# Exact widths and a contiguous row of sums in a causal attention block

## What was changed

The last key block's columns are no longer filled up to 256: the scores matmuls take exactly the keys that a query tile sees, the transpose of a tile of zeros that filled up the fourth block is gone, and copies and value matmuls of that block start at the column of its one query tile. The row of sums is written to DRAM token by token, so that what is spread back lies tile by tile, and VectorE, ScalarE and GpSimd read and write it contiguously. The order tables of all five engines are made anew; of them only the beginnings of TensorE's and VectorE's are shown.

```diff
 PE_ORDER = order("""
-T0.0 T0.1 PV7.7< S1.1 qkv6 S1.2 PV0.0 T0.2 T0.3 S1.3 qkv7 PV0.1 S2.0 PV0.2 T1.0 T1.1 S2.1 S2.2 PV0.3 out4< S2.3
+T0.0 T0.1 S1.3 qkv6 qkv7 PV0.0 T0.2 T0.3 S2.0 out4< PV0.1 PV0.2 PV0.3 S2.1 T1.0 T1.1 S2.2 out5< turn4 T1.2 PV1.0
...
 DVE_ORDER = order("""
-S1.2 qkv6 stats6 S1.3 scale5 T0.2 rope4 nbias6 T0.3 S2.0 qkv7 stats7 T1.0 S2.1 T1.1 a0 S2.2 out4< S2.3 scale6
+stats7 S2.0 qkv7 T0.2 nbias6 T0.3 out4< scale5 nbias7 S2.1 T1.0 S2.2 a0 scale6 T1.1 out5< rope5 turn4 S2.3
...
-        zeros = hide[:, 0:2 * P].bitcast(F32)
...
         def first_col(u, j):
 
             r = j - QT * (u // REP)
-            return min(max(r, 0), 2) * P
+            return max(r, 0) * P
...
         def sums_row(u):
 
-            return lb[:, u % 2, :].rearrange("p (n t) -> p t n", t=QT)
+            return by_tile(lb[:, u % 2, :])
...
-                    sp.dma_start(l_rows[u].rearrange("(p t) -> p t", t=QT), linv[:, u % 2, :]).then_inc(l_out, 16)
+                    with nc.allow_non_contiguous_dma(reason="rows of sums, token by token"):
+                        sp.dma_start(l_rows[u].rearrange("(t p) -> p t", p=P), linv[:, u % 2, :]).then_inc(l_out, 16)
...
-                    wide = cols(t, u) if cols(t, u) % 512 == 384 else -(-cols(t, u) // 256) * 256
+                    wide = cols(t, u)
...
-                        seen = j <= QT * (u // REP) + t
-                        src = weights(u, t, j * P, (j + 1) * P) if seen else zeros
-                        last = pe.transpose(t_ps[:, k % 2, t * P:(t + 1) * P], src, ident[:, :])
+                        last = pe.transpose(t_ps[:, k % 2, t * P:(t + 1) * P], weights(u, t, j * P, (j + 1) * P), ident[:, :])
```

More of the change, by code:

```diff
@@ L609 @@
-PV5.4 T5.6 T5.7 PV5.5 S7.0 S7.1 PV5.6 T6.0 T6.1 PV5.7 out3 T6.2 PV6.0 PV6.1 S7.2 turn2> T6.3 T6.4 PV6.2 S7.3
-T6.5 PV6.3 T6.6 S0.0> PV6.4 PV6.5 T6.7 T7.0 PV6.6 S0.1> PV6.7 T7.1 T7.2 turn3> PV7.0 PV7.1 T7.3 PV7.2 S0.2> T7.4
-T7.5 S0.3> PV7.3 PV7.4 T7.6 T7.7 qkv4> qkv5> PV7.5 PV7.6 S1.0>
+T0.0 T0.1 S1.3 qkv6 qkv7 PV0.0 T0.2 T0.3 S2.0 out4< PV0.1 PV0.2 PV0.3 S2.1 T1.0 T1.1 S2.2 out5< turn4 T1.2 PV1.0
+S2.3 out6< S3.0 T1.3 turn5 PV1.1 S3.1 PV1.2 T2.0 out7< S3.2 PV1.3 S3.3 T2.1 turn6 T2.2 qkv0> PV2.0 S4.0 PV2.1
@@ new lines @@
+T2.3 turn7 T3.0 PV2.2 PV2.3 S4.1 S4.2 T3.1 T3.2 qkv1> S4.3 PV3.0 S5.0 T3.3 PV3.1 S5.1 PV3.2 PV3.3 T4.0 T4.1
+qkv2> S5.2 PV4.0 T4.2 T4.3 qkv3> PV4.1 S5.3 PV4.2 T4.4 T4.5 S6.0 PV4.3 PV4.4 T4.6 T4.7 PV4.5 S6.1 PV4.6 PV4.7
+S6.2 T5.0 T5.1 out0 PV5.0 T5.2 turn0> T5.3 S6.3 out1 PV5.1 PV5.2 turn1> T5.4 T5.5 PV5.3 out2 PV5.4 T5.6 T5.7
+PV5.5 S7.0 PV5.6 S7.1 PV5.7 T6.0 T6.1 out3 T6.2 turn2> PV6.0 S7.2 PV6.1 turn3> T6.3 T6.4 PV6.2 S7.3 PV6.3 T6.5
+T6.6 PV6.4 S0.0> S0.1> T6.7 PV6.5 PV6.6 T7.0 T7.1 S0.2> PV6.7 S0.3> T7.2 PV7.0 PV7.1 T7.3 T7.4 PV7.2 S1.0> S1.1>
@@ L612 @@
+T7.5 PV7.3 PV7.4 T7.6 T7.7 PV7.5 qkv4> qkv5> S1.2> PV7.6 PV7.7
 """)
 ACT_ORDER = order("""
[L616 to L619, removed]
@@ L620 @@
-turn2> T6.3 T6.4 S7.1 S7.2 T6.5 T6.6 S7.3 T6.7 T7.0 a5 T7.1 T7.2 turn3> T7.3 S0.0> T7.4 T7.5 S0.1> S0.2> T7.6
-T7.7 a6 qkv4> S0.3>
+norm6 S2.0 T1.1 S2.1 T1.2 S2.2 turn4 norm7 S2.3 T1.3 turn5 S3.0 T2.0 a0 T2.1 turn6 S3.1 S3.2 T2.2 S3.3 qkv0>
+T2.3 turn7 a1 T3.0 T3.1 S4.0 S4.1 qkv1> T3.2 S4.2 T3.3 S4.3 T4.0 norm0> T4.1 S5.0 a2 qkv2> norm1> a3 T4.2 T4.3
+S5.1 qkv3> norm2> T4.4 T4.5 S5.2 T4.6 T4.7 S5.3 S6.0 T5.0 T5.1 T5.2 turn0> T5.3 S6.1 S6.2 norm3> S6.3 T5.4 T5.5
+turn1> T5.6 T5.7 T6.0 S7.0 T6.1 S7.1 a4 T6.2 turn2> turn3> T6.3 T6.4 S7.2 T6.5 T6.6 S7.3 T6.7 T7.0 a5 T7.1 T7.2
@@ L622 @@
+S0.0> T7.3 T7.4 T7.5 S0.1> S0.2> qkv4> T7.6 S0.3> T7.7 S1.0> a6 qkv5> norm4> T0.0> a7 T0.1> qkv6> S1.1> S1.2>
+qkv7> T0.2> norm5> T0.3> S1.3> T1.0>
 """)
 DVE_ORDER = order("""
-S1.2 qkv6 stats6 S1.3 scale5 T0.2 rope4 nbias6 T0.3 S2.0 qkv7 stats7 T1.0 S2.1 T1.1 a0 S2.2 out4< S2.3 scale6
-rope5 T1.2 S3.0 turn4 nbias7 out5< S3.1 S3.2 T1.3 T2.0 S3.3 rope6 out6< scale7 turn5 T2.1 a1 turn6 rope7 T2.2
-qkv0> S4.0 T2.3 turn7 T3.0 S4.1 S4.2 stats0> a2 S4.3 T3.1 nbias0> qkv1> T3.2 out7< S5.0 T3.3 T4.0 stats1>
@@ new lines @@
+scale7 S3.0 T1.2 out6< T1.3 turn5 S3.1 rope6 T2.0 S3.2 S3.3 a1 T2.1 turn6 rope7 T2.2 qkv0> S4.0 T2.3 turn7 T3.0
+S4.1 stats0> S4.2 a2 out7< nbias0> qkv1> T3.1 S4.3 T3.2 T3.3 S5.0 S5.1 stats1> a3 scale0> T4.0 nbias1> T4.1
+qkv2> S5.2 stats2> scale1> rope0> nbias2> T4.2 T4.3 qkv3> stats3> T4.4 T4.5 S5.3 S6.0 T4.6 T4.7 scale2> S6.1
+rope1> T5.0 a4 S6.2 T5.1 out0 T5.2 T5.3 S6.3 nbias3> turn0> out1 scale3> T5.4 T5.5 rope2> turn1> T5.6 T5.7 out2
+S7.0 S7.1 a5 T6.0 rope3> T6.1 turn2> T6.2 S7.2 turn3> T6.3 T6.4 S7.3 T6.5 T6.6 T6.7 S0.0> S0.1> T7.0 a6 T7.1
@@ L634 @@
+S0.2> T7.2 S0.3> T7.3 T7.4 T7.5 S1.0> out3 S1.1> T7.6 stats4> qkv4> T7.7 S1.2> qkv5> nbias4> stats5> scale4> a7
+S1.3> T0.0> T0.1> nbias5> qkv6> stats6> rope4>
 """)
 POOL_ORDER = order("""
-a7< shift5 stats7 sums1 shift6 sums2 shift7 a0 sums3 a1 stats0> sums4 shift0> stats1> a2 stats2> a3 stats3>
-sums5 shift1> shift2> sums6 a4 shift3> sums7 a5 a6 stats4> sums0> stats5> shift4> stats6>
+stats5 shift4 a7< stats6 stats7 shift5 sums1 shift6 sums2 shift7 a0 sums3 stats0> a1 stats1> shift0> stats2>
@@ L640 @@
+sums4 a2 shift1> a3 stats3> shift2> sums5 sums6 shift3> a4 sums7 a5 sums0> stats4> a6
 """)
 SP_ORDER = order("""
-w5> spread1 x1> store5< row2 wo0 x2> spread2 row3 load7< spread3 store6< wo1 wo2 x3> store7< wo3 load0 row4
-load1 spread4 row5 store0 x4> load2 spread5 store1 store2 load3 x5> row6 spread6 row7 spread7 load4 store3 x6>
-load5 row0> x7> spread0> x0>> w0>> w1>> w2>> row1> store4 w3>> load6 w4>>
+wo0 store5< spread2 row3 load7< wo1 x2> store6< spread3 x3> store7< row4 wo2 wo3 spread4 load0 load1 row5 store0
@@ L647 @@
+load2 spread5 store1 row6 load3 spread6 x4> store2 x5> load4 row7 spread7 store3 x6> row0> x7> load5 x0>>
+spread0> w0>> w1>> store4 w2>> load6 w3>> row1> w4>> w5>> spread1> row2> x1>>
 """)
```

## The computation

```python
qkv = jnp.einsum('bsh,oh->bso', x, w_qkv)
...
q = _layernorm(q, qn_g, qn_b)
k = _layernorm(k, kn_g, kn_b)
...
q = q * cos + _rotate_half(q) * sin
k = k * cos + _rotate_half(k) * sin
...
scores = jnp.einsum('bhqd,bhkd->bhqk', q, k) / jnp.sqrt(jnp.float32(D))
causal = jnp.triu(jnp.ones((s, s), dtype=bool), k=1)
scores = jnp.where(causal, -jnp.inf, scores)
weights = jax.nn.softmax(scores, axis=-1)
attn = jnp.einsum('bhqk,bhkd->bhqd', weights, v)
attn = attn.transpose(0, 2, 1, 3).reshape(b, s, H * D)
return jnp.einsum('bsd,od->bso', attn, w_o)
```

## Baseline

| what | before |
|---|---|
| time, median of 3 runs (lowest, highest) | 1403.76 us (1403.59, 1404.26) |
| the profiled execution: its own time, its span | 1404.47 us, 1402.7 us |
| TensorE busy | 1334.5 us (95%) |
| VectorE busy | 1019.7 us (73%) |
| ScalarE busy | 790.9 us (56%) |
| GpSimd busy | 561.8 us (40%) |
| granted TensorE clock, mean | 0.985 |
| DMA packets, and those under 512 B | 117454, 18528 |
| store of the row of sums (L875), issue to landing | 2.1 us median, 64 times |
| its way back, spread (L882), issue to landing | 4.1 us median, 64 times |

### Profiler output for the unedited kernel

The page is one execution under the profiler, slowest core; times in us unless marked ns, Lnnn a source line. Parts: engine busy times, 40 slices in busy tenths (PEclk is TensorE's granted clock), DMA queues, the critical chain, the costliest instruction groups (busy, mean ns, idle before and its releaser), DMA issues.

```text
span 1402.7 us, 21334 instructions
## 1 busy us (share of the span) xinstructions
PE 1334.5 (95%) x7334; PEld 1142.5 (81%) x7334; DVE 1019.7 (73%) x2571; ACT 790.9 (56%) x1764; POOL 561.8 (40%) x601
## 2 busy tenths in 40 slices
PE   5999999985899999999999999999999999999996
PEld 4877888864788888888888888788888888888884
DVE  6836453145878787878878798987788878887864
ACT  5734443243656666666566666656666665665741
POOL 1223222243644455354526443553454354436311
PEclk9999999996999999999999999999999999999999
DMA  7558774400531252145205413641252135202323
GB/s 231 168 208 295 276 264 165 113 31 0 151 98 46 62 151 83 38 106 157 62 16 148 154 61 107 179 144 38 68 151 76 46 95 156 75 16 46 113 68 105
DMA packets 117454, 160.17 MB, mean 114 GB/s; under 512 B 18528, under 2 KB 68192, under 8 KB 116832
## 3 DMA queue, kind: packets, MB, share of 16 engines
q1 hardware_dynamic: 117344, 158.77, 36.9%
HBM read 120.86 MB, written 37.88 MB: 113 GB/s over the span
## 4 chain that ended last, share of the span: by engine, by line
PE 83%; DVE 11%; ACT 2%; issue 2%; POOL 1%; DMA 1%; SPq 0%; POOLq 0%; DVEq 0%; ACTq 0%
PE s_ps L1162 13%; PE a_ps L1188 13%; PE s_ps L1142 12%; PE gu L520 12%; PE y_ps L1203 10%; PE t_ps L1177 8%; PE s_ps L1143 6%; PE y L535 5%; PE s_ps L1150 2%; DVE heads L1065 1%; DVE pbuf L1079 1%; DVE heads L1059 1%; DVE pT L1086 1%; DVE heads L1064 1%; DVE lb L1093 1%
## 5 line engine op out<-in xcount | busy, mean ns | idle before, releaser
L1003 ACT CAST pT<-t_ps 128x512 fp32r<-128x512 f32 (+2 forms) x384 | 181.5, 499 | 171.2 <-PE t_ps L1177 168.3
L1086 DVE TENSOR_TENSOR pT<-t_ps,pT 128x512 fp32r<-128x512 f32 (+2 forms) x384 | 214.1, 573 | 45.9 <-ACT pT L1003 45.8
L1142 PE MATMUL s_ps<-wT,xt 128*128 128x512 f32 x672 | 240.3, 399 | 1.5 <-DVE k_high L1072 1.5
L1079 DVE CUSTOM_DVE_ANT_0 pbuf<-s_ps,hide 128x256 f32<-128x256 f32 (+7 forms) x256 | 191.0, 751 | 43.3 <-PE s_ps L1162 31.6
L991 ACT ACTIVATE pbuf<-pbuf,least 128x256 f32<-128x256 f32 (+7 forms) x256 | 199.6, 783 | 27.4 <-DVE least L1079 26.4
L1162 PE MATMUL s_ps<-k_low,q 128*128 128x512 f32 (+2 forms) x768 | 202.2, 374 | 9.5 <-DVE least L1079 5.0
L1203 PE MATMUL y_ps<-woT,aT 128*128 128x512 f32 x768 | 191.2, 398 | 6.3 <-POOL aT L956 3.9
L1188 PE MATMUL a_ps<-pT,v_low 128*128 128x512 f32 (+2 forms) x768 | 188.3, 366 | 1.5 <-DVE lb L1093 0.9
L1143 PE MATMUL s_ps<-wT,xt 128*128 128x256 f32 x672 | 188.8, 281 | 0.0
L956 POOL TENSOR_TENSOR aT<-lb,aT 128x512 fp32r<-128x512 f32 x64 | 101.9, 1593 | 177.1 <-ACT aT L1011 168.7
L1177 PE MATMUL t_ps<-ident,pbuf 128*128 128x128 f32 x1152 | 170.8, 273 | 0.4 <-DVE pT L1086 0.3
(11 more groups left out here) (118 smaller groups left out, 2277.3 us busy)
## 6 DMA issues: line engine op xcount, KB each, us to landing
xt<-xT_scratch SPq DMA_DIRECT2D x56, 512.0 KB, 4.6
wT<-wqkvT_scratch SPq DMA_DIRECT2D x48, 512.0 KB, 6.4
lb<-l_scratch SPq DMA_DIRECT2D x64, 256.0 KB, 4.1
woT<-woT_scratch SPq DMA_DIRECT2D x32, 512.0 KB, 5.5
wqkvT_scratch<-stage SPq DMA_DIRECT2D x24, 512.0 KB, 3.4
xT_scratch<-xT SPq DMA_DIRECT2D x4, 2048.0 KB, 7.1
woT_scratch<-stage SPq DMA_DIRECT2D x16, 512.0 KB, 3.0
raw<-in_wqkv SPq DMA_DIRECT2D x24, 256.0 KB, 4.1
```

What stands on the lines that cost most here:

```text
L1003: act.copy(pT[:, k % PT_RING, 0, c:], t_ps[:, k % 2, c:]).then_inc(pthi_done, 1)
L1079: dve.tensor_tensor_reduce(weights(u, t, 0, cols(t, u)), s_ps[:, slot, 0:cols(t, u)], hide[:, NST * P - cols(t, u):], 1.0, HIDDEN, ALU.add ...
L1086: dve.tensor_tensor(pT[:, k % PT_RING, 1, c:], t_ps[:, k % 2, c:], pT[:, k % PT_RING, 0, c:], ALU.subtract).then_inc(ptlo_done, 1)
L1142: pe.matmul(s_ps[:, slot, 0:REP * D], lhs, wT[:, wp, c, 0:REP * D], start=first, stop=final)
```

## Measured

New time over old: 1.1298, so slower.

The kernel after takes 1587.0 us (1583.48 to 1590.19, 4 runs) against 1404.01 us for the kernel before: 1.1298 of its time, 95% interval 1.127 to 1.1326, 183 us slower. The profiled execution took 1590.19 us, with a span of 1588.4 us.

What follows compares the result with a forecast made beforehand. The prediction took TensorE to bound the kernel in the attention part, busy 1334.5 of 1402.7 us, with waits for VectorE next. Its terms, 7 + 3 + 4 - 1 = 13 us less, gave 1391 us, between 1368 and 1432.

Steps and rivals of the forecast that it cites:

- well hidden: Why writing the row of sums to DRAM as 512 single elements was allowed only 1 us: its store was hidden before.
- the store's term: Row of sums written as 512 single elements instead of 128 groups of four: 1 us allowed against the gain.
- the narrow matmuls: Named way to a slower kernel: 384 float32r matmuls under 256 columns add 42 us, about 1436 us; slower in all 0.27.
- The orders: New order tables of the engines: taken as neutral, no gain or loss in the sum.
- Zeros' transposes and narrow matmuls: TensorE, attention: 64 transposes of zeros removed, 7 us; 384 matmuls from 256 to 128 columns, about 3 us.
- the narrower evictions: Narrower evictions, counted together with the contiguous scaling of the values in one estimate of 4 us saved.
- The strongest rival: float32r matmuls under 256 columns take 0.23 us instead of 0.12; 384 add 42 us, about 1436 us; slower in all 0.27.
- Contiguous reading: VectorE's scaling of values falls from 1093 to 683 ns, ScalarE and GpSimd gain; 4 us in the chain, narrower evictions included.

## Afterwards

### Why the prediction was wrong

Forecast were 1391 us with a range up to 1432 us, and 1587.0 us were measured. The step that failed is the 1 us allowed for writing the row of sums as 512 single elements, with the reason that its store (2.1 us to land in the kernel before) was "well hidden". The rest of the sum had the right direction and was too small: 14 us less were forecast without the store's term, and 21 us less were measured with the store undone. A slower kernel had a chance of 0.27, but the way to it that was named was the narrow matmuls and not the store, so that chance is no credit to the forecast. By parts:

- **The store: forecast +1 us, measured +203.6 us. This is the main cause.** With that one line undone, so that the 2 KB go out as 128 pieces of 16 bytes and not as 512 of 4 bytes, the kernel takes 1383.4 us instead of 1587.0. The profile of the kernel before said how long the store took with its old pieces, and I carried it over to new ones. Two things were overlooked. The duration changed: the DMA queue's engine waited 8.3 us a time for the store's completion instead of 2.1. And it is not a private cost: with two loads behind one such store the DMA engines moved 24 GB/s for ten microseconds, and 131 GB/s (the load of the sums included) at the same place with that one line undone. The loads of the output weights landed in 13.2 us instead of 5.5 and those of the inputs in 7.2 instead of 4.6, so weights and inputs came late as well. TensorE waited 37.8 and 47.2 us for them, and VectorE 113.2 us for the spread sums; in the kernel before these three waits do not appear.
- **What the time consists of.** TensorE's idle time (span less busy time) is 206.9 us after and 62.2 us with the store undone, 144.7 us more; busy time is 1381.5 against 1319.3 us, 62.2 us more for the same instructions. Together that is the 206.9 us between the two spans. The second part goes with the clock. The mean granted clock is 0.933 against 0.988, and it is 0.66 in the ten microseconds from 693 us, in which TensorE stood idle for 3.2 us; a pair of matmuls of 512 and 256 columns then starts every 0.64 us (700.15 to 700.79), and every 0.35 us from 702.50 on. The rows thus show both levels, 1.2 and 2.4 GHz. The lower clock follows from the late store here, with idle time of TensorE ahead of it: with the store undone the same matmuls keep 0.988.
- **The orders: forecast 0, measured -5.3 us with the old store and reading.** But they seem to decide what the slow store costs. Put into the kernel before, with its old orders and widths, the slow store and the contiguous reading took 1468.2 us, 64 us more; in the kernel after the store costs 204 us. There VectorE waits 113.2 us for the spread sums (26.0 in the kernel with the old orders) and TensorE 37.8 us for the output weights (no such wait in the other). The widths differ between the two as well, so the share of the orders alone is argued from these waits and not shown. Calling the orders neutral holds at most while the transfers that they count on keep their times.
- **Zeros' transposes and narrow matmuls: forecast -10 us, measured -7.4 us** with the widths alone changed (interval of the ratio 0.9934 to 0.9968, or 4.5 to 9.3 us; this run holds the narrower evictions too, which the forecast had counted with the reading). A group of three matmuls of 128 columns costs 0.29 us by the distance of the starts, one of 256 columns 0.36: halving the columns saves a fifth. Within the group two distances are the 0.11 us that I read from the transposes of 128 columns, and one is 0.06. The strongest rival, a quarter of the rate below 256 columns (0.23 us each), is refuted.
- **Contiguous reading: forecast -4 us, measured -8.5 us** (in the new orders, with the old store). VectorE's scaling went from 1093 to 682 ns, 26 us of busy time in 64 units as counted. ScalarE's and GpSimd's passes became shorter too, so the 8.5 us are not VectorE's alone.
- **The sum without the store's term** would have been 1390 us (1403.8 - 14); measured with the store undone are 1383.4 us. The orders (5.3 us) and the reading (4.5 us more than forecast) more than make up for the 2.6 us that the widths fell short.

Why the store is late: 256 pieces of 8 bytes land in 3.9 us and leave the kernel at 1383.9 us; 256 pieces of 4 bytes leave it at 1575.8 us, with the queue waiting 477.0 us for them in total against 140.9. (In that last kernel the load that brings the sums back was also cut into smaller rows and landed in 7.0 us instead of 5.0, so a part of the 1575.8 us may be that; the wait of the queue is free of it.) So it is not the number of pieces; their size and how densely they lie in DRAM went together in these runs. In the packet records of the kernel after, the 512 packets of the store of 732.39 us all start between 733 and 734 us, and the queue goes on at 744.25 us. So there it is not the sending that takes long, but the time until the store counts as complete. Where other transfers are ahead in the engines, as at 691.80 us, the packets are spread over several us.

The Trainium skill, "DMA: Bandwidth & Descriptors", section "Anatomy of one DMA — SWDGE (gpsimd) path", says that the semaphore update waits until the last byte is confirmed in the target memory, and that this receipt is most of a fixed cost of about 2 us. The trace agrees with the order of events, with packets out within 1 us and the completion long behind them, but not with the size: the queue never went on earlier than 7.6 us after the issue of a store in pieces of 4 bytes. This store is issued by SyncE and not by GpSimd, and the difference between 4 and 8 bytes comes from the runs here alone.

### What to carry to other kernels

Before a store's layout is changed to make its readers contiguous, look at the size of its pieces, not at its bytes: 2 KB in pieces of 8 bytes were free here and in pieces of 4 bytes cost 204 us, to gain 8.5 us of reading. A small transfer that is "hidden" still has a completion time that others share: ask what is issued behind it in the same queue, and what in a tight order of work stands at its end. Try such a store alone before orders are made for it: it cost 64 us together with the contiguous reading in the kernel before, and 204 us behind new orders that were made on a wrong duration.

### What the runs showed of the hardware

- How late a store of 2 KB or less to DRAM is complete depends on its pieces: 128 of 16 bytes landed in 1.4 us and 256 of 8 bytes in 3.9 us (medians). 256 pieces made the queue wait 140.9 us in 51 waits (2.8 us each) with 8 bytes each, and 477.0 us in 56 (8.5 us each) with 4 bytes each. Twice as many pieces of 4 bytes added nothing to it (459.0 us in 55).
- Loads issued behind such a store can be held up with it: behind one, two loads of 512 KB shared 24 GB/s for ten microseconds, where 131 GB/s moved behind a store in pieces of 16 bytes (the load of the sums included). In another ten microseconds with such a store pending 184 GB/s moved, so the hold-up is not the same each time. Whether another queue would free the loads was not tried.
- float32r matmuls that each load their own weights cost 0.23, 0.12 and 0.097 us at 512, 256 and 128 columns (a third of the distance from one group of three to the next), so below 256 columns little is saved. Two of the three distances at 128 columns are 0.11 us.
